# A graph layer on sixteen graphs: the loop of two graphs a round replaced by sixteen written-out graphs

## What was changed

The Python helper that built first step, loop and last step now calls the step sixteen times with constant numbers, and the loop of the SyncE queue becomes a Python loop too. No loop is left in the program, every count in a wait is a constant, and so is every address. Order and content of the work on each engine stay.

```diff
-        def graphs(eng, step):
-
-
-            step(0, 0, True, False)
-            with eng.Fori(0, GRAPHS // 2 - 1) as h:
-                step(h, 1, True, True)
-                step(h + 1, 0, True, True)
-            step(GRAPHS // 2 - 1, 1, False, True)
+        def graphs(step):
+
+            for g in range(GRAPHS):
+                step(g // 2, g % 2, g < GRAPHS - 1, g > 0)
...
-            with sp.Fori(0, GRAPHS // 2 - 2) as h:
+            for h in range(GRAPHS // 2 - 2):
                 load(1, 2 * h + 3)
                 store(0, 2 * h)
                 load(0, 2 * h + 4)
...
-            graphs(act, step)
+            graphs(step)
```

More of the change, by code:

```diff
@@ L527, in step @@
                         split_at(*nxt, k)
-            graphs(dve, step)
+            graphs(step)
             add_residual(GRAPHS // 2 - 1, 1)
@@ L624, in step @@
                     add_bias(*nxt)
-            graphs(pool, step)
+            graphs(step)
             inverse_deviation(GRAPHS // 2 - 1, 1)
@@ L747, in step @@
                         transpose_x(*nxt)
-            graphs(pe, step)
+            graphs(step)
             transpose_back(GRAPHS - 1)
```

## The computation

```python
A_fwd = [A1, A2, shifted]                      # A1 and A2 are both adj
A_list = A_fwd + [jnp.swapaxes(a, 1, 2) for a in A_fwd]
A_list.append(eye)
A = jnp.stack(A_list, axis=0)
HW = jnp.einsum('bnf,rfo->rbno', features, W[:, :F]) + jnp.einsum('rd,rdo->ro', W_edges, W[:, F:])[:, None, None, :]
AHW = jnp.einsum('rbnm,rbmo->rbno', A, HW)
out = jnp.max(AHW, axis=0) + b
...
x = _layernorm(x + out, axis=-1)
```

## Where the time went without the edit

| what | before |
|---|---|
| time, median of 3 runs (lowest, highest) | 248.46 us (247.34, 248.65) |
| span of the profiled execution (its own time is one of these three; the page gives only the span) | 246.8 us |
| TensorE busy | 214.6 us, 87% of the span |
| VectorE busy | 207.2 us, 84% |
| GpSimd busy | 181.0 us, 73% |
| ScalarE busy | 165.8 us, 67% |
| moved by DMA | 43.01 MB, 174 GB/s over the span |

### Profiler output for the unedited kernel

One profiled execution on the slowest core, in us unless ns is written; L12 is line 12 of the kernel. 1 busy time (PEld: TensorE's weight loads), 2 busy tenths in 40 slices (PEclk: granted clock), 3 DMA queues, 4 the chain that ended last, 5 costly groups with the idle time before them and its releaser, 6 DMA issues.

```text
span 246.8 us, 4859 instructions
## 1 busy us (share of the span) xinstructions
PE 214.6 (87%) x934; PEld 160.8 (65%) x934; DVE 207.2 (84%) x428; ACT 165.8 (67%) x463; POOL 181.0 (73%) x192
## 2 busy tenths in 40 slices
PE   0398099799999999999999999999999999999930
PEld 0154068468686878787787778787878687877820
DVE  0226268899999999999999999999999999999761
ACT  2227262978869696859694969687885969593601
POOL 3001388797969899969898898989996989796110
PEclk9999869999999999999999999999999999999995
DMA  6999999998999998999999998999899999701011
GB/s 136 191 214 200 195 206 193 201 166 190 186 223 187 213 207 180 195 223 198 169 216 201 222 192 197 201 217 206 184 186 229 189 202 195 130 0 43 3 44 42
DMA packets 63015, 43.01 MB, mean 174 GB/s; under 512 B 4192, under 2 KB 54752, under 8 KB 63008
## 3 DMA queue, kind: packets, MB, share of 16 engines
q1 hardware_dynamic: 62880, 42.68, 93.5%
q0 software_dynamic: 128, 0.26, 0.5%
HBM read 38.73 MB, written 4.19 MB: 174 GB/s over the span
## 4 chain that ended last, share of the span: by engine, by line
PE 38%; SPq 20%; DMA 12%; issue 11%; DVE 8%; ACT 7%; POOLq 0%; DVEq 0%; ACTq 0%
SPq L202 17%; DMA xs<-in_x_dram 8%; PE rel_ps L657 6%; DMA blocks<-in_adj_dram 5%; PE rel_ps L658 4%; PE rel_ps L659 4%; PE y_ps L657 3%; DVE best L422 3%; PE y_ps L659 3%; PE y_ps L658 3%; PE z_ps L658 3%; PE z_ps L659 3%; PE z_ps L657 3%; PE rel_ps L741 2%; ACT a_hi L257 2%
## 5 line engine op out<-in xcount | busy, mean ns | idle before, releaser
L550 POOL TENSOR_TENSOR a_lo<-a,a_hi 128x512 fp32r<-128x512 f32 x60 | 76.3, 1293 | 1.6 <-ACT a_hi L257 1.6
L375 DVE STREAM_TRANSPOSE at<-blocks 128x512 f32<-128x512 f32 x64 | 44.0, 692 | 14.3 <-DMA blocks<-in_adj_dram 14.3
L267 ACT ACTIVATE at_hi<-at 128x512 fp32r<-128x512 f32 x64 | 40.9, 640 | 2.9 <-DVE at L375 2.9
L257 ACT ACTIVATE a_hi<-a 128x512 fp32r<-128x512 f32 x64 | 39.5, 617 | 4.8 <-DMA a<-in_adj_dram 4.8
L557 POOL TENSOR_TENSOR at_lo<-at,at_hi 128x512 fp32r<-128x512 f32 x30 | 38.2, 1295 | 1.4 <-ACT at_hi L267 1.4
L564 POOL TENSOR_TENSOR x_lo<-xs,x_hi 128x512 fp32r<-128x512 f32 x15 | 21.2, 1415 | 21.3 <-ACT x_hi L277 21.3
L277 ACT ACTIVATE x_hi<-xs 128x512 fp32r<-128x512 f32 x15 | 9.5, 632 | 39.8 <-DMA xs<-in_x_dram 39.8
L425 DVE TENSOR_TENSOR best<-rel_ps,best 128x512 f32<-128x512 f32 x48 | 32.9, 685 | 2.8 <-PE rel_ps L741 1.6
L285 ACT ACTIVATE o<-t,shift,rstd 128x128 f32<-128x128 f32 x62 | 25.7, 483 | 12.9 <-DVE shift L468 12.6
L594 POOL TENSOR_TENSOR rstd<-var_eps,neg_half 128x4 f32<-128x4 f32 x16 | 16.3, 1021 | 14.1 <-DVE var_eps L462 14.1
L657 PE MATMUL y_ps<-at_hi,x_hi 128*128 128x512 f32 x60 | 26.3, 438 | 0.0
(11 more groups left out here) (74 smaller groups left out, 510.2 us busy)
## 6 DMA issues: line engine op xcount, KB each, us to landing
a<-in_adj_dram SPq DMA_DIRECT2D x64, 256.0 KB, 4.8
blocks<-in_adj_dram SPq DMA_DIRECT2D x64, 256.0 KB, 8.3
xs<-in_x_dram SPq DMA_DIRECT2D x64, 64.0 KB, 6.1
out_dram<-o SPq DMA_DIRECT2D x64, 64.0 KB, 2.7
w<-in_w_dram SPq DMA_DIRECT2D x1, 448.0 KB, 10.8
bias<-in_b_dram SPq DMA_DIRECT2D x4, 64.0 KB, 5.8
tables<-in_tables_dram POOLq DMA_DIRECT2D x1, 194.5 KB, 4.0
w_edge<-in_w_dram POOLq DMA_DIRECT2D x1, 56.0 KB, 5.4
```

The lines of the kernel that those rows point to most:

```text
L257: act.activation(a_hi[odd][:, j, :], a[odd][:, j, :], ACT.Copy, accum_out=sums[odd][:, j:j + 1]).then_inc(a_hi_done, 1)
L267: act.activation(at_hi[odd][:, k, :], at[odd][:, k, :], ACT.Copy, accum_out=sums[odd][:, C + k:C + k + 1]).then_inc(at_hi_done, 1)
L375: dve.transpose(at[odd][:, k, :], blocks[odd][:, :, k * Q:(k + 1) * Q]).then_inc(at_tr, 1)
L550: pool.tensor_tensor(a_lo[odd][:, j, :], a[odd][:, j, :], a_hi[odd][:, j, :].bitcast(F32), ALU.subtract).then_inc(a_lo_done, 1)
```

## Forecast, written ahead of the run

The prediction took TensorE and VectorE as nearly full, with loop costs lengthening every second graph. A gain of 3.5 us less 1.2 us of instruction fetch left 2.3 us: 248.46 becomes about 246.2 us, range 242.5 to 250.0 us.

## Measured

Change in run time: +1.1%.

The written-out kernel takes 251.02 us (median of 4 runs, 250.84 to 251.94) against 248.52 us before: a ratio of 1.0107, 95% interval 1.008 to 1.0134. It is slower by about 2.5 us, where about 2.3 us less was forecast. The profiled execution took 251.07 us; its span is 249.0 us, against 246.8 us before.

A forecast was written before the change was run, and what follows sets the result against it.

The forecast's parts named there:

- the gain of 3.5 us: Steady part: 7 rounds of 0.5 us saved by constants, the most that the alternation of graph lengths offers.
- the price of the fetches, 1.2 us: Transfer engines: 0.21 MB more instructions, 0.5% of the traffic, at worst 1.2 us if loads set the pace throughout.
- TensorE and VectorE are nearly full in the steady part: Per graph of 12.9 to 13.4 us, TensorE was busy 12.6 to 13.3 us, VectorE 12.7 us or more.
- The long graphs of the alternation: Graphs of 13.40 us between ones of 12.90 us: the extra 0.5 us put down to branches, register sums and addresses.
- Constants take away the gap between store and adjacency load: SyncE queue: the 0.34 us gap goes, loads start earlier, and ScalarE, GpSimd and the normalization come earlier.
- Instruction fetch costs 1.2 us at worst: Transfer engines: instructions grow from 0.07 MB to about 0.28 MB, costing 1.2 us at worst.
- The strongest way to the other side: Some 21 packets hold up programs or features 0.3 us each, 6.3 us; alternation stays but for 2 us; slower: chance 0.19.

## Afterwards

### Why the prediction was wrong

The main cause of the slowdown is the fetching of TensorE's written-out program. With TensorE alone written out and all else in loops the kernel took 253.54 us against 248.72 us (ratio 1.0197, 1.0153 to 1.0241); with everything but TensorE written out it took 248.41 us (0.9977, 0.9945 to 1.0008). In its loop TensorE fetched nothing between 60 and 225 us; written out, it fetches 16 KB every 26.6 us, six times in that stretch. At such a fetch a transfer that SyncE is issuing is finished only after it: in the kernel after, an issue that otherwise takes about 0.44 us lasts up to 1.82 us and ends 0.36 to 0.39 us after the fetch, at each of the six. The node features that are then on their way come late too: ScalarE could start on them 5.74 to 6.67 us after their last issue, and 4.71 to 5.66 us in the graphs between. ScalarE waits, and through its row sums TensorE waits.

That it is the fetch, and not a new rhythm of TensorE, is read from two things. With 64 instructions of fulfilled waits put ahead of TensorE's first product the fetches came 7.0 to 7.6 us earlier, the store was short again and the block load under way was held up in its place. And with TensorE alone written out the five graphs whose features belonged to a held-up load, or were on their way during a fetch, took 13.30 to 14.39 us, the other five 12.88 to 13.25 us. In the kernel after the graphs do not part so cleanly: 13.22 to 13.58 us for the five with a fetch just before their features, 12.82 to 13.53 us for the five between.

Two steps of the prediction failed: the gain of 3.5 us, of which at most 1.4 us came, and the price of the fetches, 1.2 us, where TensorE's alone cost 4.8 us. Point by point:

- *TensorE and VectorE are nearly full in the steady part.* Right. Ten graphs of the steady part took 13.07 us each in the mean before, 13.27 us after, and 13.01 us with only the SyncE queue written out.
- *The long graphs of the alternation, 0.5 us every second graph, are the loop's cost (3.5 us).* This step failed. With everything but TensorE written out the kernel gained at most 0.55%, 1.4 us, by the interval. The trace of before speaks against it too: three graphs in a row, whose last maxima start at 160.07, 172.95 and 185.84 us, took 12.86, 12.88 and 12.89 us, although the loop closes once in every two. The long graphs are those in which the features landed late: ScalarE waited 2.56 to 3.15 us for them in the four long ones of ten (13.17 to 13.55 us), 1.67 to 2.18 us in the six others (12.85 to 12.89 us). With constants in the SyncE queue these waits shrank to 1.36 to 2.37 us, and something else took their place, as the next point says.
- *Constants take away the gap between store and adjacency load, so data come earlier.* This was right, and what was left out is what the earlier data run into. The gap fell from 0.34 us (0.74 us at the loop's end) to 0.10 us. With only the SyncE queue written out most graphs of the traced execution became shorter (seven of ten took 12.90 us in the mean), yet the kernel's time stayed the same (ratio 0.9997, 0.9961 to 1.0032). In the other three graphs GpSimd's subtraction on the earlier features started before the second one of VectorE, which then took 1.77 us instead of 0.68 us, and the graph 13.26 us or more. The queue also waited 8.7 us in total, not 1.2 us, until TensorE had finished with the features' buffer.
- *Instruction fetch costs 1.2 us at worst, as 0.21 MB more on the transfer engines.* The bytes were about right (0.17 MB more); the price was not, and this is the step that turned a gain into a loss. It was counted as a share of bandwidth, and each of the 16 KB packets was an event: at each of the six one issue in the queue that feeds the kernel lasted 1.28 to 1.82 us instead of about 0.44 us. TensorE's share alone was 4.8 us for six packets, 0.8 us each. Eight ordinary transfers of 16 KB in one row cost 0.29% (0.04 to 0.53%), and the same bytes in rows of 512 B nothing measurable: bytes are not the measure. The eleven small fetches of the other engines in that stretch cost nothing that shows, together with what constants gave: they are all there in the kernel of 248.41 us.
- *The strongest way to the other side: each of 21 further packets costs 0.3 us, which ends at 252.8 us.* The right kind of mechanism with the wrong sizes: 14 packets were added, not 21, and it is TensorE's six long ones at 0.8 us, not all at 0.3 us. That its time lies within 1.8 us of the measured one is luck.

Why did the whole change lose 2.5 us and TensorE's part alone 4.8 us? The two intervals do not overlap. Two explanations are open. The rest of the change makes most graphs shorter (12.82 us in the mean for seven of ten, with everything but TensorE written out), which could give back some 2 us. Or the place counts: the same six fetches fall on the stores in the kernel after, and three of them on loads with TensorE alone written out. No run parts the two.

Left open: why a fetch holds up SyncE for longer than a data transfer of the same 16 KB in one row, which in the steady part ran 0.8 to 0.9 us and held up an issue for 0.4 us at most; and how much of the 0.8 us comes from the held-up issue and how much from the features that were on their way. With TensorE alone written out, two graphs whose load came behind a held-up store took 13.20 and 12.88 us, which speaks for the features where the fetch meets a store. Moving the fetches 7.0 to 7.6 us earlier moved the held-up issue from the store to the block load, and the time, 250.39 us, is not apart from that of the kernel after.

### What to carry to other kernels

Before a loop is written out, ask which engine's program then has to be fetched during the run, how many bytes of it, and which queue is busy at that time; here TensorE, with 1567 of the 2953 instructions that the trace of the kernel after has between 60 and 225 us, had six fetches of 16 KB there, the four other engines together eleven of 8 KB. The engine that pays most may stay in its loop while the others are written out. Look in the trace of the kernel before for the event that the change will repeat: the first round of TensorE's loop had one such fetch at 53.3 us, and the store beside it took 2.46 us where the others took 1.85 us. And before a gap in an issuing queue is counted as a gain, ask what the earlier data will run into: here the queue then waited for TensorE, and GpSimd's work on the earlier data met VectorE's.

### What the runs showed of the hardware

- Between 60 and 225 us a transfer that SyncE was issuing while TensorE's program was fetched ended 0.36 to 0.40 us after the fetch: in six cases of six in the kernel after, five of five with TensorE alone written out, and four of six with the fetches moved; in the other two the issue had begun with the fetch or up to 0.11 us before it and was through in its usual 0.49 us. Eleven further issues that had begun between 0.36 us before the fetch's start and 0.03 us after it were through in 0.32 to 0.49 us, and it was the next one that was held up. After an ordinary transfer of 16 KB in a single row the issue under way ended 0.20 to 0.26 us after it, at each of the seven of eight at which one was under way. What couples an issue to a fetch is not shown: the traces do not say which transfer engine a packet ran on.
- How often SyncE could issue hardly depended on constants. With addresses from registers a store issue took 0.32 to 0.34 us and then 0.18 us of register work before the next; with constants the first issue of four takes 0.33 us, the others about 0.44 us, and the next follows after 0.04 us: 1.85 us and 1.78 us for four.
- Six branches back to the start of a loop of 274 TensorE instructions, at 65.7 to 196.9 us in the kernel before, came with no fetch: between 60 and 225 us it has none.
- A VectorE subtraction of 128x512 (`at_lo`) that began 0.08 to 0.51 us after the start of a subtraction of GpSimd took 1.60 to 1.78 us: three times in the steady part with the SyncE queue alone written out, four times with everything but TensorE written out, and never in the kernel before, where the longest took 0.92 us. One in the kernel before began 0.01 us after GpSimd's and took 0.68 us.
